# Row maxima of two heads in one reduction, and a score ring of three PSUM banks instead of four, in an attention and mixture-of-experts layer

## The edit

The maxima get four banks in two pairs. The matmuls of both heads of a chunk write the two banks of one pair, and one reduction of 128x2x512 takes both maxima, after the second matmul; the first matmul of a chunk waits for the reduction of the chunk two places back. The ring of exp scores and side tasks has three banks. On VectorE the side work that stood between single reductions now stands behind the reduction of the pair.

```diff
--- before.py
+++ after.py
@@ -28,8 +28,8 @@
 VW = 32
 LEAD = 12
 DRAIN = H - LEAD
-BANKS = 3
-RING_BANKS = 4
+MAX_PAIRS = 2
+RING_BANKS = 3
 SPARE_BANK = RING_BANKS - 1
 TILES_B = H * ST
 FIRST = 1
@@ -79,7 +79,7 @@
     outT = sb("outT", [P, S], F32)
 
 
-    max_ps = ps("max_ps", [P, 3, S])
+    max_ps = ps("max_ps", [P, MAX_PAIRS, 2, S])
     ring_ps = ps("ring_ps", [P, RING_BANKS, S])
     pv_ps = ps("pv_ps", [P, S])
 
@@ -177,10 +177,6 @@
             place -= RING_BANKS
         return None, 0, 0
 
-    def before_bank(n):
-
-        return n - BANKS + 1 if n >= BANKS else n - (TILES_B - 1) % BANKS if n == 0 else n - BANKS
-
     def has(task, b):
 
         if task in ("norm1", "outT", "proj"):
@@ -411,11 +407,11 @@
 
         def score_max(b, c, pair, t, slot):
 
-            n = 2 * (ST * pair + t) + slot
-            if b > 0 or n >= BANKS:
-                pe.wait_ge(max_done, TILES_B * b + before_bank(n))
+            place = ST * pair + t
+            if slot == 0 and (b > 0 or place >= MAX_PAIRS):
+                pe.wait_ge(max_done, TILES_B * b + 2 * (place - MAX_PAIRS + 1))
             rows = rows_of(parity_of(slot))
-            nc.tensor.matmul(max_ps[:, n % BANKS, :], q_main[c][rows, pair, t * P:(t + 1) * P],
+            nc.tensor.matmul(max_ps[:, place % MAX_PAIRS, parity_of(slot), :], q_main[c][rows, pair, t * P:(t + 1) * P],
                              k_main[c][rows, pair, :], start=True, stop=True).then_inc(scores_a, 1)
 
         def score_exp(b, c, u, j):
@@ -645,14 +641,14 @@
 
     @block.vector
     def _(dve):
-        def maximum(b, pair, t, slot):
-            n = 2 * (ST * pair + t) + slot
-            dve.wait_ge(scores_a, TILES_B * b + n + 1)
-
-            if pair % HP == 0 and t == 0 and slot == 0 and b >= 1:
+        def maximum(b, pair, t):
+            place = ST * pair + t
+            dve.wait_ge(scores_a, TILES_B * b + 2 * place + 2)
+
+            if pair % HP == 0 and t == 0 and b >= 1:
                 dve.wait_ge(mpart1, 2 * b - 1 + pair // HP)
-            nc.vector.tensor_reduce(neg_max[pair // HP][:, parity_of(slot), pair % HP, t:t + 1], max_ps[:, n % BANKS, :],
-                                    AX.X, ALU.max, negate=True).then_inc(max_done, 1)
+            nc.vector.tensor_reduce(neg_max[pair // HP][:, :, pair % HP, t:t + 1], max_ps[:, place % MAX_PAIRS, :, :],
+                                    AX.X, ALU.max, negate=True).then_inc(max_done, 2)
 
 
         def max_rest1(b, half, bank):
@@ -715,8 +711,8 @@
         nc.vector.memset(eps_col[:, :, 0:1], 0.0)
         nc.vector.memset(eps_col[:, :, 1:2], EPS)
         for pair in range(LEAD // 2):
-            for n in range(2 * ST):
-                maximum(0, pair, n // 2, n % 2)
+            for t in range(ST):
+                maximum(0, pair, t)
             if pair == HP:
                 max_rest1(0, 0, spare_bank)
                 max_part2(0, 0, PRO - 1)
@@ -734,8 +730,8 @@
                     dve.wait_ge(stats_done, b)
                 ahead = maxima_for(b, c, u)
                 for t in range(ST):
-                    if ahead is not None:
-                        maximum(ahead[0], ahead[2], u % 2 * 2 + t // 2, t % 2)
+                    if ahead is not None and t % 2 == 0:
+                        maximum(ahead[0], ahead[2], u % 2 * 2 + t // 2)
                     if task.startswith("norm"):
                         if t == 1:
                             invert(count, task_bank(b, u))
```

## The computation

```python
qkv = jnp.einsum('bse,ef->bsf', x, w_qkv).reshape(b, s, 3, H, D).transpose(2, 0, 3, 1, 4)
q, k, v = (qkv[0], qkv[1], qkv[2])
scale = 1.0 / np.sqrt(D).astype(np.float32)
scores = jnp.einsum('bhsd,bhtd->bhst', q, k) * scale
attn = jax.nn.softmax(scores, axis=-1)
out = jnp.einsum('bhst,bhtd->bhsd', attn, v)
out = out.transpose(0, 2, 1, 3).reshape(b, s, e)
return jnp.einsum('bse,ef->bsf', out, w_out)
...
x = _layernorm(x + _L0_attn_ref(x, L0_attn_w_qkv, L0_attn_w_out), axis=-1)
x = _layernorm(x + _L0_ffn_ref(x, ...), axis=-1)
```

## Where the time went without the edit

| | |
|---|---|
| median of 3 runs | 1010.51 us (1009.93 to 1013.52) |
| profiled execution | 1012.04 us, span 1010.2 us, granted TensorE clock 0.992 |
| TensorE busy | 959.9 us (95%), weight loads 364.7 us |
| VectorE busy | 871.4 us (86%), of it 650.3 us in 1024 reductions for the maxima |
| ScalarE busy | 708.7 us (70%), of it 540.6 us in 1024 exponentials |
| GpSimd busy | 254.2 us (25%) |

### One profiled run, no edit

The page is one execution under the profiler, slowest core; times in us unless marked ns, Lnnn a source line. Parts: engine busy times, 40 slices in busy tenths (PEclk is TensorE's granted clock), DMA queues, the critical chain, the costliest instruction groups (busy, mean ns, idle before and its releaser), DMA issues. The chain is left out here.

```text
span 1010.2 us, 18752 instructions
## 1 busy us (share of the span) xinstructions
PE 959.9 (95%) x6840; PEld 364.7 (36%) x6840; DVE 871.4 (86%) x1899; ACT 708.7 (70%) x1398; POOL 254.2 (25%) x277
## 2 busy tenths in 40 slices
PE   3799999999999999999999999999999889999993
PEld 1122333232333323232323333332322256678673
DVE  4789999999998999999999989999998478917697
ACT  2037878878887888787888878788878675344455
POOL 4102031312213030313122230303011000076376
PEclk9999999999999999999999999999999999999997
DMA  4933535354554635353645545353401070411475
GB/s 138 228 74 116 117 117 120 125 125 145 115 147 106 160 120 117 116 118 117 136 133 110 155 115 151 118 127 116 107 25 32 1 212 2 178 50 38 142 218 162
DMA packets 104700, 119.99 MB, mean 119 GB/s; under 512 B 14240, under 2 KB 85280, under 8 KB 104608
## 3 DMA queue, kind: packets, MB, share of 16 engines
q1 hardware_dynamic: 102048, 111.89, 40.9%
q0 software_dynamic: 2560, 6.90, 2.7%
HBM read 61.86 MB, written 56.10 MB: 117 GB/s over the span
## 5 line engine op out<-in xcount | busy, mean ns | idle before, releaser
L654 DVE TENSOR_REDUCE neg_max<-max_ps 128x1 f32<-128x512 f32 x1024 | 650.3, 679 | 64.3 <-PE max_ps L418 58.1
L543 ACT ACTIVATE probs<-ring_ps 128x512 f32<-128x512 f32 x1024 | 540.6, 601 | 143.1 <-PE ring_ps L436 142.9
L418 PE MATMUL max_ps<-k_main,q_main 64*128 64x512 bf16 x1024 | 379.8, 394 | 7.5 <-DMA k_tail<-qk_rows 6.3
L436 PE MATMUL ring_ps<-q_tail,k_tail 64*128 64x512 bf16 x1024 | 318.5, 379 | 0.8 <-DMA q_tail<-max_part 0.8
L426 PE MATMUL ring_ps<-q_main,k_main 64*128 64x512 bf16 x1024 | 309.3, 382 | 1.7 <-ACT probs L543 1.2
L447 PE MATMUL pv_ps<-probs,v_ones 128*32 128x512 f32 x2048 | 273.1, 605 | 0.8 <-ACT probs L543 0.8
L426 PEld LDWEIGHTS ring_ps<-q_main,k_main 64*128 64x128 bf16 x1024 | 70.1, 94 | 271.1 <-ACT probs L543 224.2
L418 PEld LDWEIGHTS max_ps<-k_main,q_main 64*128 64x128 bf16 x1024 | 95.8, 94 | 129.5 <-DVE neg_max L654 80.5
L436 PEld LDWEIGHTS ring_ps<-q_tail,k_tail 64*128 64x128 bf16 x1024 | 95.2, 95 | 17.4 <-DMA q_tail<-max_part 1.6
L329 POOL TENSOR_TENSOR z_stage<-z,attn_out 128x512 f32<-128x512 f32 x15 | 19.4, 1296 | 296.7 <-issue 274.3
L447 PEld LDWEIGHTS pv_ps<-probs,v_ones 128*32 128x32 f32 x2048 | 40.3, 108 | 80.1 <-ACT probs L543 49.8
(11 more groups left out here) (177 smaller groups left out, 821.9 us busy)
## 6 DMA issues: line engine op xcount, KB each, us to landing
qk_rows<-part SPq DMA_DIRECT2D x96, 384.0 KB, 3.3
q_main<-qk_rows SPq DMA_DIRECT2D x64, 256.0 KB
k_main<-qk_rows SPq DMA_DIRECT2D x64, 256.0 KB
sum_rows<-zero_row SPq DMA_DIRECT2D x16, 512.0 KB, 3.4
x1T<-sum_rows SPq DMA_DIRECT2D x32, 256.0 KB, 3.4
x_rows<-z SPq DMA_DIRECT2D x16, 272.0 KB, 3.4
xT<-in_xT POOLq DMA_DIRECT2D x16, 256.0 KB, 5.3
z<-in_L_attn_x SPq DMA_DIRECT2D x16, 256.0 KB, 8.3
```

Source lines behind the costliest of these rows:

```text
L418: nc.tensor.matmul(max_ps[:, n % BANKS, :], q_main[c][rows, pair, t * P:(t + 1) * P], k_main[c][rows, pair, :], start=True, stop=True).the ...
L436: nc.tensor.matmul(exp_bank(b, n), k_tail[c][rows_of(j % 2), 2 * g + j // 2, t * P:(t + 1) * P], q_tail[c][rows_of(j % 2), 2 * g + j // 2, ...
L543: nc.scalar.activation(probs[u % 2][:, j, :], exp_bank(b, n), ACT.Exp, scale=SCALE).then_inc(exp_done, 1)
L654: nc.vector.tensor_reduce(neg_max[pair // HP][:, parity_of(slot), pair % HP, t:t + 1], max_ps[:, n % BANKS, :], AX.X, ALU.max, negate=True ...
```

## A guess before measuring

TensorE, working in order, sets the pace. Added waits of 3.9 and 1.8 us a batch, 5.7 us x 15.5 batches = 88 us, less a few for opening and slack: 1010 + 78 = 1088 us, range 1045 to 1112.

## Measured

New time over old: 1.0912, so slower.

| | before | after |
|---|---|---|
| median | 1011.07 us (1009.93 to 1013.52) | 1103.96 us (1103.37 to 1104.33) |
| ratio to before | | 1.0912 (95% interval 1.0893 to 1.0931) |
| span of the profiled execution, granted clock | 1010.2 us, 0.992 | 1102.3 us, 0.99 |
| TensorE busy | 959.9 us (95%) | 1004.6 us (91%) |
| VectorE busy | 871.4 us (86%) | 844.7 us (77%) |

What follows compares the result with a forecast made beforehand.

Steps and rivals of the forecast that it cites:

- The main cause: Three-bank ring: fourth exp score needs the first's bank, still read by ScalarE; nine units, 3.9 us a batch added.
- The plain unit: Unit without side task: fourth score at +1.40 us, next unit at +2.93, 0.43 us more than 2.50.
- The gain of the merged reduction: VectorE's maxima: about 1.18 us for two of 0.63; alone gives back about 0.2 us in nine units a batch.
- The norm tasks: Two a batch: pair reduced between reciprocal and normalisation, bank released 0.9 us late for the unit behind, 1.8 us a batch.
- the units with side tasks: Units with 0.7 to 1.1 us of other work between exp scores: no wait for ScalarE's bank there.
- the ends: Opening, where only maxima run, and some slack: a few us off the 88 us sum, leaving 78 us.
- The other side: Rival: ScalarE's release hides, TensorE's removed wait for maxima counts alone, 28 us, giving 983 us; faster 0.08.

## Review

### Why the prediction was right, and which steps were off

I forecast 1088 us, within 1045 to 1112; the change was measured at 1103.96 us, ratio 1.0912 (1.0893 to 1.0931). The direction and the main mechanism were right; two steps failed, and in part the errors cancelled.

**The main cause.** TensorE sets the pace and works in order, and with a ring of three banks the fourth exp score of a four-head unit needs a bank that one of ScalarE's exponentials of the same unit still reads: the first one's, or, where a side task took a ring bank in between, the second one's. Shortening the ring from four banks to three, with nothing else changed, took the kernel from 1010.57 to 1083.64 us, and a unit without side task from 2.50 to 2.88 us. That is 73 of the 93 us.

**The plain unit.** I forecast that TensorE's wait for a row maximum would vanish, that the fourth score would start 1.40 us into the unit instead, and that the unit would take 2.93 us. The wait vanished; the score starts at 1.35 us and the unit takes 2.88. The two terms of that sum were off in opposite directions: I took a quarter of the time of four exponentials in a row, 0.515 us, as the time to the release, and added 0.17 us for the signal, which had come from dividing VectorE's reductions in the same way; the score in fact starts 0.05 us after the exponential's full duration, 0.601 us. With exponentials of half the width (0.383 us) the unit shrank by the 0.21 us that this reading gives. VectorE shows the same: its reduction that held the last row maximum up in the kernel before starts at 514.23 and takes 0.69 us, to 514.92, and TensorE's weight load follows at 514.97. In all the error is 0.05 us a unit, so the nine units without a side task or with a max task gave 3.4 us a batch and not 3.9.

```profile
514.23 0.69 DVE L654 TENSOR_REDUCE neg_max<-max_ps 128x1 f32<-128x512 f32 x1
```

**The gain of the merged reduction.** I put it at 0.2 us in nine units of a batch if it stood alone, and let the ring's wait swallow it. In the changed kernel it is swallowed: with the normalisation moved up, a batch takes 50.78 us with merged reductions, and with single ones 50.77, both on three ring banks. Merged reductions on a ring of four weren't tried: four banks of maxima, four of the ring and one of the value product make nine, and PSUM has eight (the Trainium skill, "PSUM — Partial Sum Buffer", section "PSUM: the matmul accumulator", gives "8 banks × 2 KiB" per partition; the kernel's tiles fill just these). So what the merge would be worth without the ring's wait stays open.

**The norm tasks.** VectorE takes a reciprocal and then normalises in two units of a batch, and I forecast that the unit behind each would start 0.9 us late, as a whole pair's reduction now stands between the two. It starts 0.93 us late: 4.02 us after the norm unit's start against 3.09 before. But the time is made up of two waits and not of one. The norm unit's own fourth score waits 0.28 us longer for an exponential, which I had put at nothing, and the normalisation adds 0.65 us to that. The two overlap. With the normalisation moved ahead of the second reduction the kernel took 1082.24 us instead of 1103.96, and only the units behind the norm tasks got shorter, by 0.65 us each. With exponentials of half the width the norm unit's value step came as early as before the change, and the unit behind still started 0.85 us late: that is the normalisation's wait by itself, near the 0.9 of the forecast.

**A step that failed: the units with side tasks.** I wrote that side-task units put 0.7 to 1.1 us of other work in between and don't wait for exponentials. For the long tasks that holds: with 1.1 us of projection the units take 3.59 and 3.56 us before and after. The short transposes (0.66 us) don't cover the release: the fourth score, due 1.36 us into the unit, starts at 1.84, and two norm units and the transpose unit behind one of them grew by 0.28 us each, 0.84 us a batch. My 5.7 us a batch met the measured 5.57 only because this missing term nearly made up for plain units put 0.5 us too high in sum and for the normalisation's waits, which added 1.3 us on top of the others and not 1.8.

**A step that failed: the ends.** I took 10 us off the sum for the opening and for slack. The opening, where VectorE only reduces maxima, gave 1.0 us (the first value step came at 66.18 us instead of 67.21). The last two batches cost more than an ordinary one, 9.0 us in the last and 6.4 in the one before: without maxima, units that took 1.97 us before take 2.88 after, as the same exponential holds them up. With 15.5 batches of the measured 5.57 us, 86 us, the ends should thus have added about 7 us instead of taking 10; that is the 1088 us against the measured 1104.

**The other side.** The case for a faster kernel, 983 us, needed ScalarE's release to hide. Without the ring's wait the fourth score was due 0.88 us into the unit (514.67 in the timeline before, of a unit that began at 513.79), and the release comes at 1.35: nearly half a microsecond short. Even halved exponentials, with a release at 1.13, don't hide it.

```profile
514.67 0.38 PE L426 MATMUL ring_ps<-q_main,k_main 64*128 64x512 bf16 x1
```

**A wait that recurs.** In 12 of the 16 units of every batch in the middle the fourth score waits for an exponential, and the wait comes and goes with one bank. The Trainium skill, "Perfetto Trace Analysis", section "Optimization Strategy", says that "Consistent bubbles" on the engine that should be saturated "can mean there isn't enough SBUF/PSUM for the next tile to be allocated". The trace agrees. The same page of the Trainium skill, section "Optimizing Scalar/DVE Operations", says that larger operations can improve throughput if the engine is saturated, and that breaking instructions up may help where VectorE or ScalarE isn't saturated but causes bubbles on others. In the kernel before, VectorE was busy for 43.57 us of a 46.50 us batch, and for 2.49 of the 2.50 us of a plain unit, so the first case is near; but what larger operations are worth there no run shows. The changed kernel is the second case, and the trace agrees: VectorE was busy for 42.07 us of a 52.07 us batch, and the 1.23 us reduction ahead of the normalisation made TensorE's 0.65 us bubble, which isn't there with single reductions on the same three ring banks.

### What to carry to other kernels

Before giving a buffer from one ring to another, follow the producer through one steady unit for each ring: note when it comes to each slot and when the last reader lets go of it, by the reader's full duration rather than by its pace in a row. A merged instruction buys nothing where another wait ends later, and everything queued behind it that frees a shared buffer comes later; put those releases ahead of it. Price the stretches at the ends by their own unit, not by the steady one: a stretch with less work between reuses is hurt most by a shorter ring.

### What the runs showed of the hardware

Merging two reductions of 512 columns from PSUM into one of 1024 saves little. In the opening, where VectorE does hardly anything else, the timelines of the kernel before and of the changed one show 40 single and 20 merged reductions in a row:

```profile
32.58 24.00 DVE L654 TENSOR_REDUCE neg_max<-max_ps 128x1 f32<-128x512 f32 x40 [18.87 <-PE max_ps L418]
```

```profile
33.05 22.71 DVE L650 TENSOR_REDUCE neg_max<-max_ps 128x2 f32<-128x1024 f32 x20 [19.35 <-PE max_ps L414]
```

With the 0.68 and 1.21 us that one of these takes, single reductions start 0.598 us apart ((24.00 - 0.68)/39) and merged ones 1.132 us ((22.71 - 1.21)/19): 0.064 us saved a pair. The Trainium skill, "Perfetto Trace Analysis", section "Optimizing Scalar/DVE Operations", gives a data-access overhead of about 125 ns for VectorE on PSUM, which would be saved once a pair; the trace shows half of it, and the measurement decides.

An instruction's place in a row and its release differ. Four exponentials take 2.06 us from the first start to the last end and one takes 0.601, so they start (2.06 - 0.601)/3 = 0.486 us apart; but the bank of one is free only 0.60 us after its start, and TensorE's next weight load begins 0.05 us later. With 256 columns an exponential takes 0.383 us, two in a row take 0.66 us and so start 0.28 us apart, and the weight load comes after the same 0.05 us. Dividing 2.06 by four, as the forecast did, gives neither of the two times.
